# The first edge layer of a graph network: from pairs of edge tiles to single tiles, with row-group matmuls and accumulating transposes

## The diff under test

`edge_layer0` is rewritten over single tiles. The transposed rows and the transposed dot products share one PSUM bank and one copy. The products become six matmuls of 256 columns: three on the 64 rows of the scalars, and one on 32 rows for each component of the vectors, all into one five-part PSUM layout plus a sixth part for the third path. GpSimd keeps only gathers and scatters; VectorE writes the 768 products of the vectors, and TensorE sums the three components by transposes that accumulate in PSUM. The third path's 768 products go beside the scaled ones, so that one tree of two adds sums 256 columns, and the last add and the transpose are accumulating transposes as well. The node update's weight is folded into the second path's weight at the start, and four accumulating matmuls make the finished message; a fifth matmul of 160 columns sums the edges of equal target within one tile, by one comparison of 128x128 masked to its upper triangle. Each tile's scatter waits for the one of the tile before. The three other layers are as they were. The lines removed are those of the listing above; of the new ones the core is:

```diff
+        from_index = sb("from_index", [P, 2, 4], I32)
+        to_index = sb("to_index", [P, 2, 4], I32)
+        xd = sb("xd", [P, 4, 4 * P])
+        prod = sb("prod", [P, 2, EB, FW])
+        sum4 = sb("sum4", [P, 4, FW])
+        sum2 = sb("sum2", [P, 2, 2, FW])
+        tpt = sb("tpt", [P, 2, FW])
+        msg = sb("msg", [P, 2, D])
+        hits = sb("hits", [P, 8, P])
+        seen = sb("seen", [P, 2, 4])
+        away = sb("away", [P, 2, 4])
+        move = sb("move", [P, 2, 4])
+        slot = sb("slot", [P, 2, 4], I32)
+        out = sb("out", [P, 4, D])
+        tb = ctx.enter_context(nc.psum_tensor("a_tb", [P, 8, 2 * P], F32))
+        p_xd, p_tp, p_msg, p_out = pb("p_xd"), pb("p_tp"), pb("p_msg"), pb("p_out")
+
...
+        def tile(i, k):
+            i, k = i + k // 8, k % 8
+            n = 8 * i + k
+            if isinstance(n, int) and not 0 <= n < TILES:
+                return None
+            return i, k, n
+        def tile_turns(eng, step):
+            def turn(i):
+                for k in range(8):
+                    step(i, k)
...
+            def load_attr(at):
+                if at is None or at[1] % 4:
+                    return
+                i, k, n = at
+                c = k // 4
+                need(sp, scaled, n - 4)
+                sp.nop(nofuse=True)
+                need(sp, vprod_done, n - 4)
+                sp.nop(nofuse=True)
+                sp.dma_start(attr[:, c, :, :].rearrange("p t k -> p (t k)"), dram["attr32"][bass.ds(2 * i * P + c * P, P), :]).then_inc(attr_loaded[c], 16)
...
+            def scatter(at):
...
+                i, k, n = at
+                c = k // 4
+                if k % 4 == 0:
+                    pool.wait_ge(slot_steps, 3 * (2 * i + c) + 3)
+                need(pool, scattered, 16 * n)
+                pool.wait_ge(out_copied, n + 1)
+                pool.nop(nofuse=True)
+                pool.indirect_dma_start(acc, bass.IndirectOffsetOnAxis(ap=slot[:, c, k % 4:k % 4 + 1], axis=0),
+                                        out[:, k % 4, :], None, compute_op=ALU.add).then_inc(scattered, 16)
+            def step(i, k):
+                scatter(tile(i, k - 5))
+                gather(tile(i, k + 6))
...
+            def copy_tp(at):
...
+                i, k, n = at
+                need(act, msg_ready, n - 1)
+                act.wait_ge(tp_ready, n + 1)
+                nc.scalar.copy(tpt[:, k % 2, :], p_tp[:, 0:FW]).then_inc(tp_copied, 1)
+            def copy_xd(at):
...
+                i, k, n = at
+                need(act, msg_ready, n - 3)
+                act.wait_ge(xd_ready, n + 1)
+                nc.scalar.copy(xd[:, k % 4, :], p_xd[:, :]).then_inc(xd_copied, 1)
+            def copy_out(at):
...
+                i, k, n = at
+                need(act, scattered, 16 * (n - 3))
                 act.wait_ge(out_ready, n + 1)
+                nc.scalar.copy(out[:, k % 4, :], p_out[:, 0:D]).then_inc(out_copied, 1)
+            def scale(at):
...
+                i, k, n = at
+                c = k // 4
+                need(act, sum4_done, n - 1)
+                if k % 4 == 0:
+                    act.wait_ge(attr_loaded[c], 16 * (i + 1))
+                act.wait_ge(t_ready, n + 1)
+                for b in range(EB):
+                    last = nc.scalar.activation(prod[:, k % 2, b, 0:D].rearrange("p (h c) -> p h c", h=5),
+                                                tb[:, 0:5, b * NV:(b + 1) * NV], ACT.Copy, scale=attr[:, c, k % 4, b:b + 1])
+                last.then_inc(scaled, 1)
+            def step(i, k):
+                copy_tp(tile(i, k - 2))
+                copy_xd(tile(i, k + 1))
+                copy_out(tile(i, k - 4))
+                scale(tile(i, k))
...
+            def copy_msg(at):
...
+                i, k, n = at
+                need(dve, out_ready, n - 1)
+                dve.wait_ge(msg_ready, n + 1)
+                nc.vector.tensor_tensor(msg[:, k % 2, :], p_msg[:, 0:D], w["l0_bias"][:, :], ALU.add).then_inc(msg_copied, 1)
+            def dot_products(at):
...
+                i, k, n = at
+                c, g, t = k // 4, k // 2, k % 2
+                if k % 4 == 0:
+                    dve.wait_ge(attr_loaded[c], 16 * (i + 1))
+                need(dve, xd_ready, n - 1)
+                if t == 0:
+                    dve.wait_ge(gathered[g], 32 * (i + 1))
+                    nc.vector.tensor_copy(w["z_target"][:, bass.ds(n, 2)], rows[:, g, :, D])
+                ev = attr[:, c, k % 4, EB:].rearrange("p (k b) -> p k b", k=3)
+                xv = rows[:, g, t, NS:D].rearrange("p (k a) -> p k a", k=3)
+                nc.vector.tensor_tensor(dp[:, t, :, :, :], xv.unsqueeze(2).to_broadcast([P, 3, EB, NV]),
+                                        ev.unsqueeze(3).to_broadcast([P, 3, EB, NV]), ALU.mult).then_inc(dp_ready, 1)
+            def add4(at):
...
+                i, k, n = at
+                need(dve, sum2_done, n)
+                dve.wait_ge(vprod_done, n + 1)
+                dve.wait_ge(scaled, n + 1)
+                nc.vector.tensor_tensor(sum4[:, :, :], prod[:, k % 2, 0:4, :], prod[:, k % 2, 4:8, :], ALU.add).then_inc(sum4_done, 1)
+            def add2(at):
...
+                i, k, n = at
+                need(dve, tp_ready, n - 1)
+                dve.wait_ge(sum4_done, n + 1)
+                nc.vector.tensor_tensor(sum2[:, k % 2, :, :], sum4[:, 0:2, :], sum4[:, 2:4, :], ALU.add).then_inc(sum2_done, 1)
+            def vector_products(at):
...
+                i, k, n = at
+                c = k // 4
+                dve.wait_ge(t3_ready, n + 1)
+                t3 = tb[:, 6, :].rearrange("p (b c) -> p b c", b=EB)
+                ev = attr[:, c, k % 4, EB:].rearrange("p (k b) -> p k b", k=3)
+                nc.vector.tensor_tensor(prod[:, k % 2, :, D:].rearrange("p b (k c) -> p k b c", k=3),
+                                        t3.unsqueeze(1).to_broadcast([P, 3, EB, NV]),
+                                        ev.unsqueeze(3).to_broadcast([P, 3, EB, NV]), ALU.mult).then_inc(vprod_done, 1)
+            def find_hits(at):
...
+                i, k, n = at
+                c, t = k // 4, k % 4
+                need(dve, out_ready, n - 7)
+                if t == 0:
+                    dve.wait_ge(to_loaded[c], 32 * (i + 1))
+                    need(dve, slot_steps, 3 * (2 * i + c) - 3)
+                nc.vector.scalar_tensor_tensor(hits[:, k, :], target_row[:, c, t * P:(t + 1) * P], to_index[:, c, t:t + 1],
+                                               w["upper"][:, :], ALU.is_equal, ALU.mult, accum_out=seen[:, c, t:t + 1]).then_inc(hit_done, 1)
+            def slots(at):
+                if at is None or at[1] % 4 != 3:
+                    return
+                i, k, n = at
+                c = k // 4
+                q = 2 * i + c
+                need(dve, slot_steps, 3 * q)
+                need(dve, scattered, 16 * (n - 7))
+                nc.vector.tensor_tensor(away[:, c, :], w["spare4"][:, :], to_index[:, c, :], ALU.subtract).then_inc(slot_steps, 1)
+                dve.wait_ge(hit_done, n + 1)
+                dve.wait_ge(slot_steps, 3 * q + 1)
+                nc.vector.scalar_tensor_tensor(move[:, c, :], seen[:, c, :], 1.5, away[:, c, :], ALU.is_ge, ALU.mult).then_inc(slot_steps, 1)
+                dve.wait_ge(slot_steps, 3 * q + 2)
+                nc.vector.tensor_tensor(slot[:, c, :], move[:, c, :], to_index[:, c, :], ALU.add).then_inc(slot_steps, 1)
+            def step(i, k):
+                copy_msg(tile(i, k - 3))
+                dot_products(tile(i, k + 2))
+                add4(tile(i, k - 1))
+                add2(tile(i, k - 1))
+                vector_products(tile(i, k))
+                find_hits(tile(i, k))
+                slots(tile(i, k))
...
+            def products(at):
...
+                i, k, n = at
+                xa, xb = xd[:, k % 4, 0:P], xd[:, k % 4, P:2 * P]
+                s, v0, v1 = slice(0, NS), slice(NS, NS + NV), slice(NS + NV, P)
+                pe.wait_ge(xd_copied, n + 1)
+                need(pe, scaled, n)
+                nc.tensor.matmul(tb[:, 0, :], xa[s, :], wt[s, 0:2 * P], start=True, stop=True)
+                nc.tensor.matmul(tb[:, 2, :], xa[v0, :], wt[v0, 0:2 * P], start=True, stop=True)
+                need(pe, vprod_done, n)
+                nc.tensor.matmul(tb[:, 6, :], xa[s, :], wt[s, 4 * P:6 * P], start=True, stop=True).then_inc(t3_ready, 1)
+                nc.tensor.matmul(tb[:, 4, :], xb[v1, :], wt[v1, 0:2 * P], start=True, stop=True)
+                nc.tensor.matmul(tb[:, 1, :], xa[s, :], wt[s, 2 * P:4 * P], start=True, stop=True)
+                nc.tensor.matmul(tb[:, 3, :], xb[v0, :], wt[v0, 0:2 * P], start=True, stop=True).then_inc(t_ready, 1)
+            def transposes(at):
...
+                i, k, n = at
+                g, t = k // 2, k % 2
+                need(pe, xd_copied, n)
+                pe.wait_ge(dp_ready, n + 1)
```

(174 more changed lines are left out.)

277 lines of the change are left out of this document (71 added, 206 removed).

## The computation

```python
xs, xv = _split(x, MUL0_N, MUL1_N)          # 64 scalars, 32 vectors of the node at the far end
es, ev = _split(e, MUL0_E, MUL1_E)          # 8 scalars, 8 vectors of the edge
s1 = jnp.einsum('ea,eb,abc->ec', xs, es, W1) * (1.0 / np.sqrt(MUL0_N * MUL0_E))
s2 = jnp.einsum('eai,ebi,abc->ec', xv, ev, W2) * (1.0 / (np.sqrt(3.0) * np.sqrt(MUL1_N * MUL1_E)))
out_s = (s1 + s2) * inv_sqrt2
v1 = jnp.einsum('ea,ebi,abc->eci', xs, ev, W3) * (1.0 / np.sqrt(MUL0_N * MUL1_E))
v2 = jnp.einsum('eai,eb,abc->eci', xv, es, W4) * (1.0 / np.sqrt(MUL1_N * MUL0_E))
out_v = (v1 + v2) * inv_sqrt2
...
messages = tp @ Wm + bm
agg = jax.ops.segment_sum(messages, row, num_segments=N_NODES)
upd = jnp.concatenate([node_features, agg], axis=-1) @ Wu + bu
return node_features + upd
```

## Where the time went without the edit

| what | value |
|---|---|
| time, median of 3 executions | 8521.9 us |
| the profiled execution: time, span | 8509.36 us, 8507.7 us |
| first and last start of the first layer's large matmul (L466) | 353.8 us, 3036.3 us |
| 350 to 2950 us (2600 us): TensorE busy | 2597.99 us |
| the same stretch: VectorE busy | 2534.54 us |
| the same stretch: GpSimd busy | 2076.39 us |
| the same stretch: ScalarE busy | 1470.71 us |
| the same stretch: granted TensorE clock | 0.99 of full speed |
| 1500 to 2500 us: GpSimd's two products and sums per tile (L245, L248), mean | 1825 ns, 1014 ns |
| 1500 to 2500 us: GpSimd's scatter and gather instruction (L229, L218), mean | 1928 ns, 1005 ns |
| 1500 to 2500 us: VectorE's 128x640 add (L381), mean | 1366 ns |

### Its profile

One profiled execution on the slowest core, in us unless ns is written; L12 is line 12 of the kernel. 1 busy time (PEld: TensorE's weight loads), 2 busy tenths in 40 slices (PEclk: granted clock), 3 DMA queues, 4 the chain that ended last, 5 costly groups with the idle time before them and its releaser, 6 DMA issues. The chain is left out here.

```text
span 8507.7 us, 164342 instructions
## 1 busy us (share of the span) xinstructions
PE 7387.4 (87%) x38228; PEld 5507.9 (65%) x38228; DVE 6092.7 (72%) x19739; ACT 3818.7 (45%) x10886; POOL 5677.0 (67%) x4712
## 2 busy tenths in 40 slices
PE   8899999999999989888888798888887988888820
PEld 8755555555555568666666686767776867767710
DVE  3499999999999978666666685444446854444468
ACT  3355555555555568322222583222225832222245
POOL 1378788887888832688888425888884268888831
PEclk9899999999999999899998998898989988898965
DMA  6422222222222257444444574444445744444467
GB/s 204 134 45 49 49 49 49 48 49 49 49 45 49 50 157 255 106 73 74 73 73 72 158 257 114 74 75 74 75 74 168 256 105 74 74 76 74 76 207 265
DMA packets 679339, 866.66 MB, mean 102 GB/s; under 512 B 227082, under 2 KB 467854, under 8 KB 679270
## 3 DMA queue, kind: packets, MB, share of 16 engines
q0 software_dynamic: 363776, 514.66, 30.0%
q1 hardware_dynamic: 315206, 350.90, 14.4%
q10 hardware_dynamic: 288, 0.33, 0.0%
HBM read 446.72 MB, written 418.76 MB: 102 GB/s over the span
## 5 line engine op out<-in xcount | busy, mean ns | idle before, releaser
L768 PE MATMUL c_p_z<-s_c_same_b,s_c_mid 128*128 128x256 f32 x3528 | 1307.2, 457 | 331.5 <-DVE s_c_mid L732 328.3
L621 POOL DMA_INDIRECT base<-s_c_out,s_c_slot x784 | 1273.4, 1624 | 276.0 <-issue 236.4
L610 POOL DMA_INDIRECT s_c_rows<-table,s_c_from_index x1176 | 1195.7, 1017 | 386.4 <-issue 351.9
L295 ACT ACTIVATE a_prod<-a_t,a_attr 128x160 f32<-128x160 f32 x3136 | 1023.0, 392 | 787.5 <-PE a_t L467 778.1
L649 ACT COPY s_c_zt<-c_p_z 128x768 f32<-128x768 f32 x588 | 470.0, 799 | 2005.6 <-PE c_p_z L769 2005.6
L229 POOL DMA_INDIRECT base<-a_out,a_slot x392 | 755.9, 1928 | 418.3 <-issue 322.9
L781 PE MATMUL c_p_out<-w_c_out,s_c_zt 128*128 128x160 f32 (+3 forms) x7056 | 997.9, 294 | 2.3 <-ACT s_c_out L660 1.7
L466 PE MATMUL a_t<-w_l_w,a_xt 128*128 128x384 f32 (+1 forms) x2352 | 976.6, 497 | 0.0
L781 PEld LDWEIGHTS c_p_out<-w_c_out,s_c_zt 128*128 128x128 f32 x7056 | 959.7, 203 | 2.9 <-ACT s_c_out L660 2.0
L768 PEld LDWEIGHTS c_p_z<-s_c_same_b,s_c_mid 128*128 128x128 f32 x3528 | 627.1, 222 | 500.8 <-DVE s_c_mid L732 455.3
L769 PEld LDWEIGHTS c_p_z<-s_c_same_a,s_c_mid 128*128 128x128 f32 x3528 | 790.6, 224 | 143.9
(11 more groups left out here) (141 smaller groups left out, 16879.8 us busy)
## 6 DMA issues: line engine op xcount, KB each, us to landing
s_n_src<-base SPq DMA_DIRECT2D x392, 320.0 KB, 3.2
base<-s_n_bout POOLq DMA_DIRECT2D x294, 320.0 KB, 2.5
table<-s_n_tout POOLq DMA_DIRECT2D x294, 320.0 KB, 3.4
s_c_target_row<-dst_row SPq DMA_DIRECT2D x294, 256.0 KB, 2.9
acc<-w_zeros SPq DMA_DIRECT2D x49, 648.0 KB, 4.4
s_n_agg<-acc SPq DMA_DIRECT2D x98, 324.0 KB, 3.3
f_src<-x SPq DMA_DIRECT2D x98, 322.0 KB, 3.3
base<-f_bout POOLq DMA_DIRECT2D x98, 320.0 KB, 3.9
```

The lines of the kernel that those rows point to most:

```text
L295: last = nc.scalar.activation(prod[:, t, b, :], tb[k][:, D * (b % 3):D * (b % 3) + D], ACT.Copy, scale=attr[:, j // 2, 2 * (j % 2) + t, b: ...
L610: pool.indirect_dma_start(rows[:, j, t, :], None, table, bass.IndirectOffsetOnAxis(ap=from_index[:, c, 2 * r + t:2 * r + t + 1], axis=0)). ...
L621: pool.indirect_dma_start(acc, bass.IndirectOffsetOnAxis(ap=slot[:, j % 4, t:t + 1], axis=0), out[:, j % 2, t, :], None, compute_op=ALU.ad ...
L768: nc.tensor.matmul(z, mid[:, s, 1, k, :], same_b[:, s, :], start=True, stop=False)
```

## Expected

TensorE (5.4 us), the products-and-scaling loop (5.3) and possibly the scatters (up to 5.9) were to bound the first layer at about 5.5 us a tile instead of 6.85: 392 x 1.35 = 530 us less, 7990 us, range 7750 to 8310.

## Timing with the edit

Slower: a run takes 3.5% more time than it did.

The kernel takes 8842.26 us (median of 4 executions, 8821.45 to 8902.44) against 8521.73 us before; the ratio is 1.0352, with a 95% interval of 1.0251 to 1.0454. The change makes it slower. (Single executions of the kernel before took 8512 to 8659 us, at a granted clock of 0.922 to 0.905 over the whole kernel; the ratios here are formed over all executions but a slow one, and so are not the quotients of the medians.)

What follows compares the result with a forecast made beforehand.

Steps and rivals of the forecast that it cites:

- the time of the six products: First layer, TensorE: six products between 1.3 us (32-row beside 64-row) and 3.7 us (in series with pauses); 2.4 taken.
- The rest of TensorE's tile: First layer, TensorE besides the products: twelve transposes 1.3 us, five 160-column matmuls 1.5 us a tile.
- The 0.3 us that were added for waits: First layer, TensorE: waits included with products, transposes and 160-column matmuls, making about 5.4 us a tile.
- The strongest way to the other side: First layer: every product pauses, 3.7 us; TensorE 7.3 us a tile, kernel about 8700 us; no chance of its own.
- A chance of 0.06: Whole kernel: the chance forecast for the change being slower by over 2%.
- VectorE's tile: First layer, VectorE: two 768-wide products at 0.95, adds 1.3 and 0.65, the rest 0.9; 4.75 us a tile.
- ScalarE's: First layer, ScalarE: eight scalings at 0.33 to 0.39 us and copies of 1.3; 4.2 us a tile.
- The loop of the scatters: First layer: each scatter waits for the last, 4.0 us to landing plus handing over, up to 5.9 us a tile.
- The loop of products and scaling: First layer: banks all filled before ScalarE starts, read before refilling; products 2.4 plus scaling 2.9, 5.3 us a tile.

## Afterwards

### Why the prediction was wrong

The forecast was 7990 us, faster by over 2%, in 7750 to 8310 us. The kernel took 8842.26 us. The main cause: the change's six products alternate between 64 and 32 rows, so that none runs beside another and each waits about 0.2 us more; and in that long run of them TensorE's clock drops to half, to 0.85 on average. With only the order of the products changed, so that the three of 64 rows come before the three of 32, the kernel took 7942.76 us, 899.5 us less, at the full clock. The order is thus shown to be the cause of both; what in it brings the clock down stays open.

- **What limits.** The forecast took TensorE and VectorE as the limits before and said that both must need less time a tile for the layer to shrink. That held: only VectorE did, and the layer grew. TensorE is busy for 2599.27 of 2600 us after the change, and VectorE only for 1472.07.
- **The step that failed first: the time of the six products.** The forecast put it between 1.3 us, with the 32-row products beside the 64-row ones, and 3.7 us, in series with a pause each, and took 2.4. They took 3.75 us, the upper bound. The row that priced it, 0.62 us from a 64-row product to a 128-row one where 0.43 us stands between two of equal shape, was read, and then a middle was taken without a reason, as if part of the pauses would go. In the order of the change none goes, since every product follows one of another shape. The middle needs another kernel: sorted by shape the six take 2.54 us, with all six at 64 rows three pairs run side by side (1.50 us), and with all at 128 rows they follow at 0.43 us. That the sorted kernel came out near the forecast of 7990 us is no merit of the forecast, which was made for the alternating one. The Trainium skill, in "TensorEngine Tiling (Array Packing)", section "Key Properties", says that changing the tiling mode, not just the tile, drains TensorE; the 0.62 against 0.43 us and the sorted order agree.
- **The rest of TensorE's tile** was forecast right in its sum, 1.3 us of transposes and 1.5 us of 160-column matmuls against 2.83 us measured; in its parts two small errors cancel (1.48 and 1.35 us). The 0.3 us that were added for waits did not come: TensorE had none.
- **The step that was missing: the clock.** The sum took full speed for granted, as before had it (0.99). At full speed the new tile would be 6.58 us, 0.28 us less than before; it took 7.68. The clock is worth 430 us, more than the whole loss of 320 us. With the products at 3.75 us and the clock full, the kernel would have taken about 8410 us (an estimate, 8842 - 430): above the range, but still a little faster than before. So the products alone took the time out of the range, and the clock made the kernel slower than before. In 315 us of the trace the clock fell 18 times, each time 2.8 us or more into the six products and while the fifth or the sixth ran. With TensorE's other work made less (six of the twelve transposes gone) the clock went down to 0.62 and the kernel to 9408.7 us; with all twelve transposes and the products over 128 rows it was full, and the kernel took 7979.23 us. The Trainium skill, in "TensorE: Matmul & The Clock Gate", section "What's actually happening", describes a gate with the two levels 1.2 and 2.4 GHz, set by how busy the array has been; this trace shows the two levels, but with TensorE's busy time at 100% at both, so the busy share in the profile does not tell the level.
- **The strongest way to the other side**, that every product pauses as where shapes change, was the right one, with the right 3.7 us for the products, but it was given 8700 us from a wrong sum: it let the five 160-column matmuls pause too (0.46 us each), where they took 0.27 us, and it left the clock out. Two errors of opposite sign brought its time near the measured one, which is luck. A chance of 0.06 was far too little for something that a row of the trace showed.
- **VectorE, ScalarE and the scatters.** VectorE's tile was forecast at 4.75 us and took 4.36 us (566.24 us for 130 tiles); ScalarE's at 4.2 and took 3.4. The loop of the scatters, each of which waits until the one before has landed, was feared at up to 5.9 us a tile; it did not limit, and with all products in 64 rows a tile took 4.64 us. The loop of products and scaling, forecast at 5.3 us, was no limit in the change either, since TensorE's other 2.83 us cover the scaling of 2.4 us (310.0 us for 130 tiles). In the 64-row kernel it began to bind: TensorE waited 103 us for the scaling.
- **What stays open** is which property of that run of products brings the clock down: the pauses, the length of the run, or how sparsely it uses the array in time. The pauses as a sum don't explain it: weight loads stood idle for "issue", with nothing waited for, 345 of 1000 us before (clock 1.00) and 303 of 1000 us after (clock 0.85). Nor does a change of shape by itself: the kernel before goes from 128 to 32 rows and back again and again (starts at 2106.69, 2107.48, 2107.87 and 2108.50 us) at the full clock. Before, though, matmuls over 128 rows stand between the pauses; after, the pauses follow one another for 3.75 us, among products of 64 rows or fewer. The sorted order shortens the run to 2.54 us and takes out its pauses at once.

### What to carry to other kernels

In these runs row groups of TensorE ran side by side only with neighbours of the same shape: pad a 32-row product with zero weights to the 64 rows of its neighbour (7673 us here) or at least sort the products by shape (7943 us) rather than alternate (8842 us). Price a change of shape by the distance of two starts in the trace (0.62 against 0.43 us here), and count one for every change in the order in which the products are issued, not a middle. And where a change puts matmuls on few rows in one long run, look at the granted clock: a TensorE that is busy for 100% can still run at half speed, and taking other work off it can make that worse.

### What the runs showed of the hardware

- Two 64-row products in different row groups start within 0.01 us of each other and run together, and so do two 32-row ones (both at 1703.02 us in the sorted kernel); a 64-row and a 32-row one in different row groups run one after the other and start 0.62 us apart.
- With alternating products, halving the transposes (VectorE adds instead) lowered the granted clock from 0.85 to 0.62 and made the kernel 566 us slower. In 315 us of each of these two traces every rise of the clock lies 2.6 us or more into the tile's other work, or in the first 0.6 us of the next products.
- With all products in 64 rows and the three on the scalars put first, a matmul started in the profile before one that stands ahead of it in the program (line 450 at 1701.35 us, line 449 at 1701.77), in another row group. It did so in all 392 tiles, and the length of the whole, 2.04 us for six, bears it out. The Trainium skill, in "TensorE: Matmul & The Clock Gate", section "Step-by-step: what each phase is for", says that the matmuls themselves stay in program order; this trace differs, and the measurement decides.
